# A decay ahead of two activation-table changes, in a shared PSUM bank, and C's transposes moved from slot 51 to slot 43

## The chip, the cores and the metric

The kernel runs on one core of one Trainium2 chip. The metric is the device time of one execution, in microseconds (us). The engines are called as the profile calls them: PE (TensorE, with PEld for its weight loads), DVE (VectorE), ACT (ScalarE), POOL (GpSimd) and SP (SyncE, which here only issues DMAs).

## What is computed

One Mamba layer with a feed-forward block, over 16 sequences of 2048 tokens with 256 features, in float32. The input is first group-normalised, and at the end it is added again. What matters here is the selective scan and what feeds it:

```python
xz = x @ in_proj_w.T + in_proj_b
xi, z = jnp.split(xz, 2, axis=-1)
xi = silu(conv(xi))
x_dbl = xi @ x_proj_w.T
dt, B, C = x_dbl[..., :16], x_dbl[..., 16:32], x_dbl[..., 32:]
delta = softplus(dt @ dt_proj_w.T + dt_proj_b)
def step(h, inp):
    d_t, B_t, C_t, u_t = inp
    dA = jnp.exp(d_t[..., None] * A)
    h = dA * h + (d_t * u_t)[..., None] * B_t[:, None, :]
    y = jnp.einsum('bdn,bn->bd', h, C_t)
    return (h, y)
y = ys + xi * Dp
y = y * silu(z)
h = layer_norm(h + y @ out_proj_w.T)
h = layer_norm(h + ffn2(relu(ffn1(h))))
```

There are 512 inner channels (4 blocks of 128 partitions) and 16 states, so a scan over one block of tokens is 4 x 16 = 64 independent scans.

## The kernel before

The tokens are cut into 64 **chunks** of 512, four to a sequence. A chunk that begins a sequence is called a start chunk (there are 16); its scans start from zero, the others from a carry. The program of every engine is written out by hand as periods of 64 **slots**, s = 0 to 63, one scan of the chunk c to a slot, and beside the scan of chunk c each slot holds pieces of other chunks: "front" (projections, convolution, softplus of chunk c+1), "back" (output projection and feed-forward of c-1), "end" (last norm of c-2), "early" (first transposes of c+2). There is no scheduler: each engine runs its list in the order of `period`, and semaphores hold it where data or a buffer is missing. An instruction that waits holds all that stand behind it on its engine.

What goes on in a slot:

- **ACT** writes dA, the decay exp(delta * A), with `decay` (L806) into a PSUM bank, one slot ahead of its scan. There are two decay banks, so the decay of scan s waits until scan s-2 is done.
- **POOL** multiplies delta * u by B (`times_b`, L954).
- **DVE** runs the scan (`scan`, L1116), which needs the decay and POOL's product. In odd slots it adds a product with C to y (`add_state`, L1129).
- **PE** transposes the four token blocks of a state n, one to a slot (`turn_h`, L519), after the four scans of that state, into two banks in turn. Two of the four results are scaled by C on DVE, two on ACT: `keep_tile` (L817) in slots 4n+6, and `scale_last_tile` (L824) in slots 4n+8. The transposes of later blocks wait until these have emptied their bank: in slots 4n+5 PE waits for `scale_last_tile` of the state before, in slots 4n+7 for `keep_tile` of the same state.

Three shared banks, FB0 to FB0+2, serve everything else, and a table, `BANK_USE`, says in which order the users take them: PE waits with `bank_free` until the user before has read its bank.

ACT changes its activation table three times in a period, to SiLU (`silu_u`, slot 36, L762 to L766), softplus (slot 51, L796 to L799) and SiLU again (`silu_z`, slot 58, L769 to L772), each time with a load, one activation of 2048 columns and a load back. `decay` stands first in each slot of ACT, `front_step` behind it.

The x-projection is on PE in slots 38 to 41 (`x_proj`, L486, which waits for `silu_u`); ACT copies its result in slot 42 (`keep_xd`, L778). From it PE makes the four blocks of delta's input in slots 43, 45, 47 and 49 (`dt_proj`, L504), which ACT copies in slots 44, 46, 48 and 50 (`keep_dt`, L793), and C's rows are transposed (`turn_c`, slot 51, L496) and copied in ACT's slot 53 (`keep_c`, L786). The first layer norm of chunk c-1 is in ACT's slots 40 and 41 (`norm`, L844); it needs a root that POOL works out in its slot 46 (`root`, L968 to L973), behind a product that waits for scan 38. The feed-forward stands on PE in slots 48 to 63 (L601, L614 to L620).

```python
def decay(c, s):
    n, j = s // JB, s % JB
    if s == 0:
        wait(act, sp_set, c, 1, 1)
    wait(act, scanned, c, STEPS, s - NDA + 1)
    act.activation(decay_bank(s), delta[:, par(c), j, :], ACT.Exp,
                   scale=a_neg[:, j, n:n + 1]).then_inc(da_set, 1)
```

## Time and profile before

| | |
|---|---|
| median of 3 runs | 8311.52 us (8310.77 to 8315.86) |
| the profiled execution, device time | 8314.13 us |
| its span in the trace | 8312.3 us |
| busy: DVE, PE, POOL, ACT | 7343.8, 7059.2, 6591.7, 6336.9 us |
| mean granted clock of PE | 0.939 of 2.4 GHz |
| scans (L1116) of 128x512 | 4096, 1270 ns with a carry, 1210 ns without |
| decays (L806) of 128x512 | 4096, 690 ns |
| table loads (L762, L766, L796, L799, L769, L772) | 64 each, 1283 ns |
| SiLU and softplus of 128x2048 | 64 of each of three, 1911 or 1912 ns |

A line of the timeline gives start, duration, engine, line, operation, tiles and count; in brackets the idle time of the engine just before it and what ended that. Lines of the same kind that follow each other are merged, so that "x2" means two instructions in the time given. Durations of neighbours overlap a little in the pipeline of an engine, so the cost of an instruction in a queue is read from start to start. A PE time is modelled at its end. The releaser of a wait is the one that came last by the semaphores' record, and it can be another than the one named.

### The profile page before, as it was taken

The numbers are of one execution on the slowest core, as the hardware profiler recorded it, in microseconds if no ns is written. First come the engines' busy times: TensorE is split into PE (matmuls) and PEld (weight loads), VectorE is DVE, ScalarE is ACT, GpSimd is POOL, SyncE is SP. The second block draws the span as 40 slices with busy tenths as digits, with TensorE's granted clock in tenths as the row PEclk, the third lists the DMA queues.
The fourth block names the chain that finished last, engine by engine and source line by source line (L and its number), as shares of the span: only waits on it lengthen the run. The fifth ranks groups of instructions, "written<-read, shape, count | busy, mean of one in ns | idle before, by whom it ended". The sixth has DMA issues, their size and how long they took to land.

```text
span 8312.3 us, 122937 instructions
## 1 busy us (share of the span) xinstructions
PE 7059.2 (85%) x39336; PEld 5065.6 (61%) x39336; DVE 7343.8 (88%) x9056; ACT 6336.9 (76%) x9556; POOL 6591.7 (79%) x6212
## 2 busy tenths in 40 slices
PE   5888888888888888888888888888888888888886
PEld 4566566666666666666665666666666666666655
DVE  5998998988988988988989989889889889889896
ACT  1778778778778778778777787787787787787874
POOL 1788888888878878888888888888788788888886
PEclk8899999999999999999999999999999999999998
DMA  6111111111111111111111111111111111111111
GB/s 190 43 44 51 48 44 51 48 43 51 48 43 49 46 47 48 44 50 48 45 49 48 43 50 48 43 50 48 43 49 45 47 48 44 49 48 45 49 45 32
DMA packets 489046, 416.05 MB, mean 50 GB/s; under 512 B 288834, under 2 KB 355779, under 8 KB 488404
## 3 DMA queue, kind: packets, MB, share of 16 engines
q1 hardware_dynamic: 488404, 408.19, 17.0%
q8 instruction: 317, 5.19, 0.3%
q14 instruction: 325, 2.66, 0.1%
HBM read 372.45 MB, written 35.65 MB: 49 GB/s over the span
## 4 chain that ended last, share of the span: by engine, by line
PE 27%; DVE 25%; issue 24%; ACT 18%; POOL 4%; DMA 1%; DVEq 1%; SPq 0%; ACTq 0%; POOLq 0%
DVE h L1116 11%; PE ps L519 7%; DVE y L1129 6%; PE ps L524 5%; ACT ps L806 4%; POOL dbu L954 3%; PE ps L601 3%; PE ps L581 2%; PE ps L476 2%; ACT hs L824 2%; ACT hs L817 2%; DVE st L1167 2%; DVE ps L1103 2%; PE ps L614 2%; DVE v L1103 1%
## 5 line engine op out<-in xcount | busy, mean ns | idle before, releaser
L954 POOL TENSOR_TENSOR dbu<-du,bb 128x512 f32<-128x512 f32 x4096 | 5155.0, 1276 | 1303.9 <-DVE h L1116 1294.0
L1116 DVE TENSOR_TENSOR_SCAN h<-ps,carry,dbu 128x512 f32<-128x512 f32 x3072 | 3834.5, 1270 | 450.5 <-ACT ps L806 303.3
L806 ACT ACTIVATE ps<-delta,a_neg 128x512 f32<-128x512 f32 x4096 | 2808.2, 690 | 1312.3 <-DVE h L1116 1302.5
L519 PEld LDWEIGHTS ps<-cst,h 128*128 128x128 f32 x16384 | 1997.7, 148 | 2394.3 <-issue 712.6
L519 PE MATMUL ps<-cst,h 128*128 128x128 f32 x16384 | 2670.6, 289 | 901.6 <-DVE y L1129 433.8
L1129 DVE SCALAR_TENSOR_TENSOR y<-ps,cs,y 128x512 f32<-128x512 f32 x1920 | 1397.5, 728 | 127.8 <-PE ps L519 126.5
L1116 DVE TENSOR_TENSOR_SCAN h<-ps,dbu 128x512 f32<-128x512 f32 x1024 | 1215.9, 1210 | 202.4 <-ACT ps L806 158.6
L524 PE MATMUL ps<-cst,hs 128*128 128x128 f32 x8192 | 1289.3, 289 | 51.3 <-ACT nrm L844 30.5
L476 PE MATMUL ps<-xn,w_in 128*128 128x512 f32 x2048 | 1131.0, 637 | 183.1 <-DVE v L1103 147.6
L524 PEld LDWEIGHTS ps<-cst,hs 128*128 128x128 f32 x8192 | 1032.3, 151 | 86.0 <-issue 84.7
L824 ACT ACTIVATE hs<-ps,cs 128x512 f32<-128x512 f32 x1024 | 690.4, 674 | 118.7 <-PE ps L519 118.5
L817 ACT ACTIVATE hs<-ps,cs 128x512 f32<-128x512 f32 x1024 | 690.7, 675 | 81.7 <-PE ps L519 80.1
L601 PE MATMUL ps<-h,w_f 128*128 128x512 f32 x1024 | 558.0, 629 | 0.9 <-ACT h L850 0.9
L614 PE MATMUL ps<-w_f,ff 128*128 128x256 f32 x2048 | 533.8, 383 | 0.8 <-ACT ff L856 0.8
L581 PE MATMUL ps<-w_out,u 128*128 128x256 f32 x2048 | 528.1, 381 | 0.8 <-DVE u L1153 0.8
L941 POOL TENSOR_TENSOR du<-delta,u 128x512 f32<-128x512 f32 x256 | 317.7, 1273 | 197.3 <-ACT delta L798 186.4
L476 PEld LDWEIGHTS ps<-xn,w_in 128*128 128x128 f32 x2048 | 335.7, 203 | 227.0 <-issue 168.4
L1103 DVE SCALAR_TENSOR_TENSOR ps<-xi,w_cv,ps 128x512 f32<-128x512 f32 x512 | 381.3, 745 | 44.2 <-ACT ps L752 8.8
L614 PEld LDWEIGHTS ps<-w_f,ff 128*128 128x128 f32 x2048 | 348.9, 190 | 38.1 <-ACT ff L856 1.6
L581 PEld LDWEIGHTS ps<-w_out,u 128*128 128x128 f32 x2048 | 350.2, 191 | 27.6 <-DVE u L1153 1.0
L529 PEld LDWEIGHTS ps<-u,d_diag 128*128 128x128 f32 x2048 | 288.4, 214 | 30.6 <-issue 30.6
L844 ACT ACTIVATE nrm<-ps,rt,rs 128x256 f32<-128x256 f32 x512 | 258.6, 557 | 62.3 <-POOL rt L973 62.3
(108 smaller groups left out, 7237.7 us busy)
## 6 DMA issues: line engine op xcount, KB each, us to landing
bb<-b_rows SPq DMA_DIRECT2D x1024, 256.0 KB, 3.1
xt<-in_x SPq DMA_DIRECT2D x64, 512.0 KB, 4.3
ff<-in_x SPq DMA_DIRECT2D x128, 256.0 KB, 4.0
out<-xt SPq DMA_DIRECT2D x128, 256.0 KB, 4.2
u<-in_x SPq DMA_DIRECT2D x8, 2048.0 KB, 8.1
sz<-in_x SPq DMA_DIRECT2D x8, 2048.0 KB, 10.9
b_rows<-xd SPq DMA_DIRECT2D x64, 32.0 KB, 3.2
w_in<-in_win_t SPq DMA_DIRECT2D x1, 1024.0 KB
```

The lines of the kernel that those rows point to most:

```text
L476: mm = pe.matmul(bank("front", g), w_in[:, f, j * P:(j + 1) * P], xn[:, par(c), f, :], start=(f == 0), stop=(f == FB - 1))
L519: mm = pe.transpose(turned_bank(i)[:, j * P:(j + 1) * P], state(c, n)[:, j, q * P:(q + 1) * P], ident)
L524: return pe.matmul(dst[:, j * P:(j + 1) * P], src[:, j * P:(j + 1) * P], ident, is_transpose=True, start=first, stop=False, skip_group_che ...
L581: pe.matmul(dst[:, r * DM:(r + 1) * DM], u[:, par(c), j, q * P:(q + 1) * P], w_out[:, j, :], start=(j == 0), stop=False)
L601: mm = pe.matmul(back_bank(K_FF1 + m), w_f1[:, f, m * P:(m + 1) * P], h1[:, f, :], start=(f == 0), stop=(f == FB - 1))
L614: pe.matmul(dst[:, r * DM:(r + 1) * DM], ff[:, m, q * P:(q + 1) * P], w_f2[:, m, :], start=(m == 0), stop=False)
L806: act.activation(decay_bank(s), delta[:, par(c), j, :], ACT.Exp, scale=a_neg[:, j, n:n + 1]).then_inc(da_set, 1)
L817: act.activation(hs2[:, a % NKEPT, :], turned_bank(1), ACT.Identity, scale=cs[:, par(c), TURN[1], n:n + 1]).then_inc(kept_tile, 1)
L824: act.activation(hs[:, n % 2, :], turned_bank(Q - 1), ACT.Identity, scale=cs[:, par(c), Q - 1, n:n + 1]).then_inc(scaled, 1)
L954: pool.tensor_tensor(dbu[:, n % 2, j, :], du[:, j, :], bb[:, a % NBB, :], ALU.mult).then_inc(dbu_set, 1)
L1116: dve.tensor_tensor_scan(state(c, n)[:, j, :], decay_bank(s), dbu[:, n % 2, j, :], 0.0 if at_start(c) else carry[:, n, j:j + 1], ALU.mult, ...
L1129: dve.scalar_tensor_tensor(out=dst, in0=src, scalar=cn, in1=dst, op0=ALU.mult, op1=ALU.add).then_inc(summed, 1)
```

## The change

A third bank for a decay twice in a period. The decay of scan 38 goes into shared bank FB0+1 ("guest" 0), which `keep_o` has left in slot 34 and the x-projection takes in slot 38; it is issued in slot 36, right behind the decay of scan 37 and ahead of the change to SiLU. The decay of scan 53 goes into the same shared bank ("guest" 1), which `keep_dt` leaves in slot 50, and is issued in slot 51 ahead of the change to softplus. Behind each guest the next two decays are issued a slot earlier than before (scans 39 and 40 in slots 37 and 38; 54 and 55 in slots 52 and 53); the third is in its old place, so ACT's slots 39 and 54 have no decay. The two decay banks are counted without the guests. So that the bank is free from slot 50 on, `turn_c` moves from slot 51 to slot 43, ahead of `dt_proj`, into bank FB0+0, and `keep_c` from slot 53 to slot 43. The x-projection now waits for scan 38, and the third burst (slot 54) for scan 53 in place of `keep_c`.

```diff
+GUESTS = (38, 53)
...
-G_XT, G_XI, G_Z, G_XD, G_DT, G_C = 0, 2, 6, 10, 11, 15
+G_XT, G_XI, G_Z, G_XD, G_C, G_DT = 0, 2, 6, 10, 11, 12
...
         def decay_bank(s):
-            return ps[:, DA0 + s % NDA, :]
+            if s in GUESTS:
+                return shared_bank("guest", GUESTS.index(s))
+            return ps[:, DA0 + (s - sum(g < s for g in GUESTS)) % NDA, :]
+
+        def decay_before(s):
+
+            for _ in range(NDA):
+                s -= 1
+                while s in GUESTS:
+                    s -= 1
+            return s
+
+        def decay_slot(s):
+            return s - LEAD - any(g <= s <= g + NDA for g in GUESTS)
...
-                     ("end", E_N3T + 1, 1), ("front", G_XD, 1), ("burst", 1, 2), ("front", G_DT, 1),
+                     ("end", E_N3T + 1, 1), ("guest", 0, 1), ("front", G_XD, 1), ("burst", 1, 2), ("front", G_C, 0), ("front", G_DT, 1),
...
-                     ("back", K_FF1, 2), ("front", G_DT + 3, 1), ("back", K_FF1 + 1, 0), ("front", G_C, 1),
+                     ("back", K_FF1, 2), ("front", G_DT + 3, 1), ("back", K_FF1 + 1, 0), ("guest", 1, 1),
...
+            def guest_read(k, c):
+                wait(pe, scanned, c, STEPS, GUESTS[k] + 1)
...
+                if s == 43: turn_c(c)
                 if s in DT_AT: dt_proj(c, DT_AT.index(s))
-                if s == 51: turn_c(c)
...
-                wait(act, scanned, c, STEPS, s - NDA + 1)
+                if s not in GUESTS:
+                    wait(act, scanned, c, STEPS, decay_before(s) + 1)
+                elif s == GUESTS[0]:
+                    if exists(after(c, -2)):
+                        wait(act, o_set, after(c, -2), FB, FB)
+                    if exists(after(c, 1)):
+                        wait(act, z_set, after(c, 1), JB, JB)
+                else:
+                    wait(act, scanned, c, STEPS, GUESTS[0] + 1)
+                    if exists(after(c, 1)):
+                        wait(act, dt_set, after(c, 1), JB, JB)
...
-                if s == 53: keep_c(c)
+                if s == 43: keep_c(c)
...
-                    if s + LEAD < STEPS and "scan" in parts: decay(c, s + LEAD)
+                    for t in range(s + LEAD, min(s + LEAD + 2, STEPS)):
+                        if decay_slot(t) == s and "scan" in parts: decay(c, t)
```

The order of the instructions, at the three places of which the prediction speaks; line numbers are each kernel's own (the decay is L806 before and L834 after).

ACT in slots 35 to 40, before: decays 36 and 37, `scale_last_tile`, the change to SiLU and back, then decay 38.

```order
L806 ACTIVATE ps<-delta,a_neg 128x512 x2
L824 ACTIVATE hs<-ps,cs 128x512
L762 ACT_TABLE_LOAD
L765 ACTIVATE u<-v 128x2048
L766 ACT_TABLE_LOAD
L806 ACTIVATE ps<-delta,a_neg 128x512
L730 ACTIVATE xres<-xn 128x512
L806 ACTIVATE ps<-delta,a_neg 128x512
L817 ACTIVATE hs<-ps,cs 128x512
L806 ACTIVATE ps<-delta,a_neg 128x512
L730 ACTIVATE xres<-xn 128x512
```

The same place in the changed kernel:

```order
L834 ACTIVATE ps<-delta,a_neg 128x512 x3
L852 ACTIVATE hs<-ps,cs 128x512
L780 ACT_TABLE_LOAD
L783 ACTIVATE u<-v 128x2048
L784 ACT_TABLE_LOAD
L834 ACTIVATE ps<-delta,a_neg 128x512
L748 ACTIVATE xres<-xn 128x512
L834 ACTIVATE ps<-delta,a_neg 128x512
L845 ACTIVATE hs<-ps,cs 128x512
L748 ACTIVATE xres<-xn 128x512
```

Decay 38 has gone ahead of the loads, and the first decay behind them is that of scan 39; up to `keep_tile` (L817, now L845) as many instructions stand behind the reload as before.

PE in slots 42 to 44 of the changed kernel: the transposes of the state, two groups of transposes back, then C's (L514, L496 before) ahead of `dt_proj`.

```order
L537 MATMUL ps<-cst,h 128x128 x4
L542 MATMUL ps<-cst,hs 128x128 x8
L537 MATMUL ps<-cst,h 128x128 x4
L542 MATMUL ps<-cst,hs 128x128 x4
L514 MATMUL ps<-cst,xd 128x16 x4
L522 MATMUL ps<-xd,w_dt 128x512
L537 MATMUL ps<-cst,h 128x128 x4
```

And ACT in slots 42 to 44 of the changed kernel: `keep_tile`, `keep_xd`, a decay, `keep_c`, a decay, `scale_last_tile`, `keep_dt`.

```order
L845 ACTIVATE hs<-ps,cs 128x512
L796 ACTIVATE xd<-ps 112x512
L834 ACTIVATE ps<-delta,a_neg 128x512
L804 ACTIVATE cs<-ps 128x64
L834 ACTIVATE ps<-delta,a_neg 128x512
L852 ACTIVATE hs<-ps,cs 128x512
L811 ACTIVATE delta<-ps 128x512
```

Before, the four small transposes stood on PE in slot 51 and nothing was between the two decays on ACT; now ACT's copy of C waits for PE within the same slot.

ACT in slots 50 to 54, before: `keep_ff`, the last `keep_dt`, decay 52, the change to softplus and back, decay 53, `scale_last_tile`.

```order
L856 ACTIVATE ff<-ps,b_f 128x512
L793 ACTIVATE delta<-ps 128x512
L806 ACTIVATE ps<-delta,a_neg 128x512
L796 ACT_TABLE_LOAD
L798 ACTIVATE delta<-delta 128x2048
L799 ACT_TABLE_LOAD
L806 ACTIVATE ps<-delta,a_neg 128x512
L824 ACTIVATE hs<-ps,cs 128x512
L856 ACTIVATE ff<-ps,b_f 128x512
L806 ACTIVATE ps<-delta,a_neg 128x512
L786 ACTIVATE cs<-ps 128x64
```

The same place in the changed kernel:

```order
L884 ACTIVATE ff<-ps,b_f 128x512
L811 ACTIVATE delta<-ps 128x512
L834 ACTIVATE ps<-delta,a_neg 128x512 x2
L814 ACT_TABLE_LOAD
L816 ACTIVATE delta<-delta 128x2048
L817 ACT_TABLE_LOAD
L834 ACTIVATE ps<-delta,a_neg 128x512
L852 ACTIVATE hs<-ps,cs 128x512
L884 ACTIVATE ff<-ps,b_f 128x512
L834 ACTIVATE ps<-delta,a_neg 128x512
```

One decay more stands ahead of the change to softplus; behind the reload there is still one decay ahead of `scale_last_tile` (L824, now L852).

## Rows read from the trace of the kernel before

**Rows 1.** The page, part 1: busy time, share and instructions of each engine.

```profile
PE 7059.2 (85%) x39336; PEld 5065.6 (61%) x39336; DVE 7343.8 (88%) x9056; ACT 6336.9 (76%) x9556; POOL 6591.7 (79%) x6212
```

**Rows 2.** Waits over the whole span: engine, line, releaser: total, times, longest.

```profile
ACT ps L806 <- DVE h L1116: 1302.5, 1744, 2.4
...
DVE h L1116 <- ACT ps L806: 461.9, 410, 37.6
```

**Rows 3.** Timeline of DVE, chunk 31: slots 37, 38, 53, 57 and 60.

```profile
4155.93 0.37 DVE L1172 BATCH_NORM_AGGREGATE mv<-st 128x2 f32<-128x6 f32 x4
4158.23 2.46 DVE L1116 TENSOR_TENSOR_SCAN h<-ps,carry,dbu 128x512 f32<-128x512 f32 x2 [1.93 <-ACT ps L806]
...
4185.23 1.28 DVE L1116 TENSOR_TENSOR_SCAN h<-ps,carry,dbu 128x512 f32<-128x512 f32 x1 [3.47 <-ACT ps L806]
...
4193.37 0.75 DVE L1129 SCALAR_TENSOR_TENSOR y<-ps,cs,y 128x512 f32<-128x512 f32 x1 [0.83 <-PE ps L519]
...
4202.10 1.28 DVE L1116 TENSOR_TENSOR_SCAN h<-ps,carry,dbu 128x512 f32<-128x512 f32 x1 [2.74 <-PE ps L519]
```

**Rows 4.** Timeline of ACT, chunk 31, slots 36 to 38: from the load to `keep_tile`.

```profile
4152.92 1.28 ACT L762 ACT_TABLE_LOAD   x1
...
4157.43 0.69 ACT L806 ACTIVATE ps<-delta,a_neg 128x512 f32<-128x512 f32 x1
...
4158.58 0.67 ACT L806 ACTIVATE ps<-delta,a_neg 128x512 f32<-128x512 f32 x1
4159.19 0.67 ACT L817 ACTIVATE hs<-ps,cs 128x512 f32<-128x512 f32 x1
```

**Rows 5.** Timeline of PE, chunk 31, slots 39, 41 and 43.

```profile
4159.91 0.66 PE L519 MATMUL ps<-cst,h 128*128 128x128 f32 x4 [1.89 <-ACT hs L817]
...
4163.96 0.63 PE L524 MATMUL ps<-cst,hs 128*128 128x128 f32 x4 [0.56 <-ACT nrm L844]
...
4167.60 1.12 PE L504 MATMUL ps<-xd,w_dt 17*128 17x512 f32 x2
```

**Rows 6.** Timeline of ACT, chunk 31, slots 40, 42 and 43 with 44.

```profile
4162.80 1.02 ACT L844 ACTIVATE nrm<-ps,rt,rs 128x256 f32<-128x256 f32 x2 [0.62 <-POOL rt L973]
...
4166.40 0.61 ACT L778 ACTIVATE xd<-ps 112x512 f32<-112x512 f32 x1
4166.88 1.32 ACT L806 ACTIVATE ps<-delta,a_neg 128x512 f32<-128x512 f32 x2
```

**Rows 7.** Timeline of ACT, chunk 31, slots 50 to 52.

```profile
4176.96 0.69 ACT L806 ACTIVATE ps<-delta,a_neg 128x512 f32<-128x512 f32 x1 [0.48 <-DVE h L1116]
...
4178.73 0.59 ACT L793 ACTIVATE delta<-ps 128x512 f32<-128x512 f32 x1
...
4179.92 1.28 ACT L796 ACT_TABLE_LOAD   x1
...
4185.07 0.67 ACT L824 ACTIVATE hs<-ps,cs 128x512 f32<-128x512 f32 x1
```

**Rows 8.** Timeline of PE, chunk 31, slots 51 to 53.

```profile
4181.66 0.42 PE L496 MATMUL ps<-cst,xd 16*128 16x16 f32 x4
4182.00 0.66 PE L519 MATMUL ps<-cst,h 128*128 128x128 f32 x4
...
4185.79 0.96 PE L519 MATMUL ps<-cst,h 128*128 128x128 f32 x4 [2.27 <-ACT hs L824]
```

**Rows 9.** Timeline of ACT, chunk 31, slots 58 and 59 with 60.

```profile
4196.05 0.69 ACT L817 ACTIVATE hs<-ps,cs 128x512 f32<-128x512 f32 x1 [1.24 <-PE ps L519]
...
4201.27 1.30 ACT L806 ACTIVATE ps<-delta,a_neg 128x512 f32<-128x512 f32 x2
```

**Rows 10.** PE in slots 53 to 56 of chunks 29 and 31: stretch, length, busy, clock.

```profile
3933.76:3941.77 8.01, 8.01 (x45) 1.00 0.10 33
4185.79:4195.36 9.57, 9.57 (x45) 0.82 0.08 29
```

**Rows 11.** Timeline of ACT, chunk 32, a start chunk: the last `keep_dt`, slot 50.

```profile
4304.02 0.60 ACT L793 ACTIVATE delta<-ps 128x512 f32<-128x512 f32 x1 [0.36 <-PE ps L504]
```

More of the change, by code:

```diff
@@ L368, in layer_kernel @@
         BANK_OF = {(kind, k): b for kind, k, b in BANK_USE}
-        assert len(BANK_OF) == GF + GB - 1 + GE + 1 + BURSTS
+        assert len(BANK_OF) == GF + GB - 1 + GE + 1 + BURSTS + len(GUESTS)
         def shared_bank(kind, k):
@@ L415, in front_read @@
                     wait(pe, xd_set, c, 1, 1)
-                elif k < G_C:
+                elif k == G_C:
+                    wait(pe, cs_set, c, 1, 1)
+                else:
                     wait(pe, dt_set, c, JB, k - G_DT + 1)
-                else:
-                    wait(pe, cs_set, c, 1, 1)
             def end_read(k, c):
@@ L441, in burst_read @@
                 wait(pe, flushed, c, BURSTS, k + 1)
-            READ = {"early": front_read, "front": front_read, "back": back_read, "end": end_read, "burst": burst_read}
-            OFFSET = {"early": 2, "front": 1, "burst": 0, "back": -1, "end": -2}
+            def guest_read(k, c):
+                wait(pe, scanned, c, STEPS, GUESTS[k] + 1)
+            READ = {"early": front_read, "front": front_read, "back": back_read, "end": end_read, "burst": burst_read,
+                    "guest": guest_read}
+            OFFSET = {"early": 2, "front": 1, "burst": 0, "guest": 0, "back": -1, "end": -2}
             def bank_free(kind, k, c):
@@ L804, in decay @@
                     wait(act, sp_set, c, 1, 1)
-                wait(act, scanned, c, STEPS, s - NDA + 1)
+                if s not in GUESTS:
[5 more added lines that the diff above has]
+                        wait(act, z_set, after(c, 1), JB, JB)
+                else:
+                    wait(act, scanned, c, STEPS, GUESTS[0] + 1)
+                    if exists(after(c, 1)):
+                        wait(act, dt_set, after(c, 1), JB, JB)
                 act.activation(decay_bank(s), delta[:, par(c), j, :], ACT.Exp,
```

## The prediction

> **What bounds the kernel now.** I read the page first, then the waits, then the timeline of one chunk on every engine. The page has no engine at its limit: DVE is busiest with 88%, PE follows with 85% [rows 1]. The waits show a loop: ACT's decays wait for DVE's scans (two banks, so the decay of scan s waits for scan s-2), and in some places DVE's scans wait for ACT's decays [rows 2]. The timeline tells where. In chunk 31 DVE stands still for 1.93 us ahead of scan 38, 3.47 us ahead of scan 53 and 2.74 us ahead of scan 60 [rows 3], each time while ACT changes its table. The last of the three is put down to PE, but the transposes that scan 60 needs are those of slot 55, long done; the row to look at is the decay that ACT issues at 4201.27 after its reload [rows 9], 0.83 us ahead of the scan. At scan 38 that distance is 0.80 us, from 4157.43 to 4158.23 [rows 3, 4].
>
> So the table changes bound DVE. But DVE is not what the end of a chunk hangs on between the second and the third change. There PE stands for 2.27 us in slot 53, until `scale_last_tile` (L824) comes from ACT after the softplus [rows 7, 8]; from there it works without a gap, 9.57 us busy in 9.57 us up to slot 57 [rows 10]. `keep_tile` of slot 58 has waited 1.24 us for that PE [rows 9], and the third table change stands right behind it on ACT. DVE meanwhile waits for PE (0.83 us at slot 57, [rows 3]). The path is thus: softplus, L824, PE's slots 53 to 57, third change, scan 60, then DVE to the end of the chunk. What counts is when L824 comes, not how far DVE has got.
>
> **The change part by part**, in chunk 31, each time against now.
>
> First guest. One decay more stands ahead of the load. In ACT's queue a decay costs 0.61 us, from 4158.58 to 4159.19 [rows 4]. Scan 38 no longer waits and starts when DVE is ready, about 0.3 us after the aggregates at 4155.93, so 4156.2 in place of 4158.23 [rows 3]. Scan 39 now meets the reload: its decay starts at 4157.43 + 0.61, its scan 0.80 later, at 4158.84. Now it starts half-way through the pair, at about 4159.43. DVE gains some 0.6 us here, not 1.93. `keep_tile` (4159.19) has as many instructions behind the reload as before and comes 0.61 later, and so does PE's slot 39, which waits for it (4159.91, [rows 4, 5]).
>
> The early scan 38 lets POOL make its root about 2 us earlier, and the wait of 0.62 us ahead of `norm` goes [rows 6]. ACT's later decays come about 0.7 earlier, those of scans 42 to 44 included. PE's gap of 0.56 ahead of L524, which was a wait for the same `norm`, goes too [rows 5]: PE, 0.6 late, is spared the gap and its pick-up, and enters slot 42 some 0.2 earlier than now.
>
> C's transposes. `turn_c` costs PE 0.34 us from start to start, 4181.66 to 4182.00 [rows 8]. In slot 51 that was free, since PE waits 2.27 us at slot 53 anyway. In slot 43 it stands at about 4167.60 - 0.2 = 4167.4 and ends 0.42 later, at 4167.8; `dt_proj` behind it comes about 0.1 later than now. `keep_c` on ACT stands behind the decay at 4166.88 - 0.7, which takes 0.69 and is over at 4166.9, and waits 0.9 us for PE. That is the added wait: behind it stand the decay of scan 45 and `keep_dt`, and DVE and PE wait for them. The decay comes at about 4167.9; now it is the second of the pair at 4166.88 [rows 6], at 4167.5. DVE keeps 0.3 to 0.4 of its lead. For the wait the trace has no row. From below it is nothing (ACT arrives after PE), from above 0.9 and the 0.6 by which PE was late at slot 39, 1.5; I take 0.9, by the rows of the two queues.
>
> Slots 44 to 50. The last `keep_dt` (4178.73, [rows 7]) starts now when ACT gets to it. The decay two places ahead waits 0.48 for DVE, so DVE's lead could bring it 0.3 to 0.4 forward; but it also needs PE's last `dt_proj`, and PE, with C's transposes in front, comes no earlier than now. Between nothing and 0.4 I take 0.2 earlier.
>
> Second guest. Again 0.61 on ACT, ahead of the softplus: its load starts 0.61 - 0.2 = **0.4 later** than 4179.92, and L824 (4185.07) and PE's slot 53 (4185.79) with it [rows 7, 8]. Scan 53 starts some 3.8 us earlier, at once after scan 52, and scan 54 about 1.2 earlier (a scan and an `add_state`, less one decay). But PE carries the path from here, later by 0.4, and DVE's lead becomes a longer wait at slots 55 to 60. So does the whole rest of the chunk.
>
> Start chunks are worse. In chunk 32 the last `keep_dt` already waits 0.36 us for PE [rows 11], because the scans without a carry leave PE no slack. There the 0.61 of `keep_tile` and the 0.34 of `turn_c` pass through: 0.95, and with the guest's 0.61 some 1.6 us.
>
> At nothing I cost the other index changes, the x-projection's wait for scan 38 (over at about 4157.5; the projection moves by 0.5 into a gap of 1.89, [rows 5]) and the third burst's wait for scan 53, which is over before PE's slot 53. Without the gap the first would cost PE 0.5.
>
> Sum. 62 of 64 periods have both the scans and the front that the change touches: 47 x 0.4 + 15 x 1.6 = 43 us. On the profiled execution's 8314.1 this is **8357 us**; the median of the runs is 2.6 lower, the span 1.8. From below, if PE did not hold `keep_dt` and DVE's whole 0.7 reached slot 51, a chunk would lose nothing, 8308 to 8314; from above, 1.6 in every one of 62 is 99 us, 8413. I take the sum, nearest to the rows of both kinds of chunk.
>
> **The rivals.** *Faster.* DVE's gaps are the limit, and a third bank fills part of them: 0.6 + 1.2 us in 62 periods, 110 us, 8204. It decides if PE reaches slot 57 earlier; the busiest engine being DVE [rows 1] speaks for it, PE's 9.57 us without a gap [rows 10] and `keep_tile`'s wait for it [rows 9] against. This is what a rule of the Trainium skill would have: by "Perfetto Trace Analysis", section "Optimization Strategy", bubbles that come back on the engine that should be saturated can mean that the next tile finds no SBUF or PSUM. The trace agrees that the bubbles come back and that decays wait for banks, but not that DVE ends the chain there.
>
> *No change.* ACT arrives at the softplus 0.6 earlier and the guest is paid for: 8308 to 8330. ACT's wait of 0.48 for DVE at slot 50 [rows 7] speaks for it, PE's last `dt_proj` against.
>
> *Slower still, by PE's clock.* In slots 53 to 56 PE took 8.01 us at a granted clock of 1.00 in chunk 29, and 9.57 at 0.82 in chunk 31, where part of the stretch was at 1.2 in place of 2.4 GHz [rows 10]; it had stood still for 2.27 us just ahead [rows 8]. The change makes this pause some 0.7 us longer (0.34 and 0.4), and the one ahead of slot 39, after which the clock was full, about as long as now but later. If the clock falls there too, slots 39 to 43 take up to 1.56 us longer, just where `keep_c` and `keep_dt` wait: in half the periods 48 us more, 8405; in all 8454.
>
> That the change does not do what it says, with the guests held behind a wait, has no chance of its own: they wait for copies that ACT itself has made before, and the order has them ahead of the loads.
>
> **How the numbers follow.** Forecast 0.62, no change 0.16, faster 0.12, slower still 0.10. The range leaves out the faster case, the lower edge of no change and most of the slowest: 8308 to 8405; the forecast's own range is 8325 to 8405. About 0.2% (16.6 us) is what a measurement of this kernel can tell from no change, 8295 to 8328. Faster: 0.12 and 0.01 of the no-change case, 0.13. Same: 0.15 of that case and 0.02 of the forecast's low end, 0.17. Slower: 0.60 and 0.10, 0.70.
>
> **What would show it.** In the changed profile: no idle time ahead of scan 38, about 1.4 us ahead of scan 39; none ahead of scan 53, about 2.5 ahead of scan 54; a wait of ACT's `keep_c` for PE, around 0.9 us a period; none of `norm` for POOL; PE's wait for `scale_last_tile` at slot 53 near 3.0 in place of 2.27, and longer waits of DVE for PE at slots 55 to 59. Periods longer by about 0.4 us, start chunks by more. I am wrong if PE's slot 53 comes no later after scan 0 than now, or if the stretch from there to slot 57 gets shorter.

## The result, and the profile after

The change makes the kernel slower by 0.6%: a median of 8366.0 us (8363.9 to 8369.6, 4 runs) against 8311.2 us (8290.8 to 8315.9), ratio 1.0058, 95% interval 1.0046 to 1.007. The prediction had 8357 us and "slower" as its likeliest case. The profiled execution took 8369.57 us (span 8367.8), 55.4 us more than that of before.

The page, part 1, of the changed kernel: no engine does noticeably more work than before [rows 1]; the time is in waits.

```profile
PE 7071.0 (85%) x39336; PEld 5066.6 (61%) x39336; DVE 7363.1 (88%) x9056; ACT 6327.8 (76%) x9556; POOL 6603.7 (79%) x6212
```

The waits over the whole span. The loop between decays and scans is as before [rows 2], with DVE's waits for decays 58 us shorter (461.9 to 404.4). What has come in their place are waits that go through PE: PE waits longer for `scale_last_tile` (now L852), DVE's `add_state` (L1158) longer for PE, and `keep_c` (L804) waits for C's transposes, which it did not before. The waits of `norm` for POOL are down from 68 to 6 in 64 chunks.

```profile
ACT ps L834 <- DVE h L1145: 1308.0, 1737, 2.4
...
DVE h L1145 <- ACT ps L834: 404.4, 464, 35.7
PEld ps L537 <- ACT hs L852: 358.6, 388, 4.6
DVE y L1158 <- PE ps L537: 227.4, 219, 2.4
...
ACT cs L804 <- PE ps L514: 62.1, 64, 1.4
...
ACT nrm L872 <- POOL rt L1002: 42.6, 6, 14.6
```

The first two of these waits in the kernel before:

```profile
PEld ps L519 <- ACT hs L824: 265.9, 309, 3.9
...
DVE y L1129 <- PE ps L519: 126.5, 127, 2.4
```

Timeline of DVE, chunk 31, whose scan 0 starts at 4120.22 (4082.16 before): slots 38 and 39, 53 to 60.

```profile
4194.50 1.25 DVE L1145 TENSOR_TENSOR_SCAN h<-ps,carry,dbu 128x512 f32<-128x512 f32 x1
4197.13 1.28 DVE L1145 TENSOR_TENSOR_SCAN h<-ps,carry,dbu 128x512 f32<-128x512 f32 x1 [1.38 <-ACT ps L834]
...
4218.30 2.45 DVE L1145 TENSOR_TENSOR_SCAN h<-ps,carry,dbu 128x512 f32<-128x512 f32 x2
...
4223.65 1.28 DVE L1145 TENSOR_TENSOR_SCAN h<-ps,carry,dbu 128x512 f32<-128x512 f32 x1 [2.26 <-ACT ps L834]
...
4227.87 0.75 DVE L1158 SCALAR_TENSOR_TENSOR y<-ps,cs,y 128x512 f32<-128x512 f32 x1 [1.17 <-PE ps L537]
...
4236.41 0.75 DVE L1158 SCALAR_TENSOR_TENSOR y<-ps,cs,y 128x512 f32<-128x512 f32 x1 [1.25 <-PE ps L537]
...
4240.50 1.28 DVE L1145 TENSOR_TENSOR_SCAN h<-ps,carry,dbu 128x512 f32<-128x512 f32 x1 [2.74 <-PE ps L537]
```

The guests do what they were built for: scan 38 no longer waits (1.93 before, [rows 3]), and scan 53, second of the pair at 4218.30, starts at once (3.47 before). The gaps are 1.38 us ahead of scan 39 and 2.26 ahead of scan 54 instead. But what DVE gained is gone again by scan 56, which starts 0.39 us later after scan 0 than before: in slot 55 `add_state` now waits 1.17 us for PE. The waits for PE behind it, 0.79 us in slot 57 (not shown) and 1.25 in slot 59, were there before (0.83, [rows 3], and 1.25), and the gap of 2.74 us ahead of scan 60 is the same to the last digit.

Timeline of ACT, chunk 31: slots 36 and 38 (load and `keep_tile`), 43 (`keep_c`), 50 to 52 (last `keep_dt`, decays 52 and 53, softplus, L852), 58 (`keep_tile`).

```profile
4191.81 1.28 ACT L780 ACT_TABLE_LOAD   x1
...
4198.10 0.67 ACT L845 ACTIVATE hs<-ps,cs 128x512 f32<-128x512 f32 x1
...
4205.92 0.23 ACT L804 ACTIVATE cs<-ps 128x64 f32<-128x64 f32 x1 [0.76 <-PE ps L514]
...
4216.53 0.59 ACT L811 ACTIVATE delta<-ps 128x512 f32<-128x512 f32 x1
4217.01 1.31 ACT L834 ACTIVATE ps<-delta,a_neg 128x512 f32<-128x512 f32 x2
4218.34 1.28 ACT L814 ACT_TABLE_LOAD   x1
...
4223.48 0.67 ACT L852 ACTIVATE hs<-ps,cs 128x512 f32<-128x512 f32 x1
...
4234.46 0.69 ACT L845 ACTIVATE hs<-ps,cs 128x512 f32<-128x512 f32 x1 [1.24 <-PE ps L537]
```

Counted from scan 0, the last `keep_dt` starts at 96.31 us (4216.53 - 4120.22), 0.26 earlier than before (4178.73 - 4082.16 = 96.57, [rows 7]); the softplus load behind the extra decay at 98.12, 0.36 later (97.76); L852 0.35 later. `keep_tile` of slot 58 waits the same 1.24 us for PE [rows 9].

Timeline of PE, chunk 31: slots 39, 43, 53 and 57.

```profile
4198.82 0.66 PE L537 MATMUL ps<-cst,h 128*128 128x128 f32 x4 [1.83 <-ACT hs L845]
...
4205.47 0.23 PE L514 MATMUL ps<-cst,xd 16*128 16x16 f32 x1
4205.48 0.69 PE L522 MATMUL ps<-xd,w_dt 17*128 17x512 f32 x1
4205.56 0.33 PE L514 MATMUL ps<-cst,xd 16*128 16x16 f32 x3
4206.02 0.59 PE L522 MATMUL ps<-xd,w_dt 17*128 17x512 f32 x1
...
4224.21 1.12 PE L537 MATMUL ps<-cst,h 128*128 128x128 f32 x4 [3.38 <-ACT hs L852]
...
4233.76 0.66 PE L537 MATMUL ps<-cst,h 128*128 128x128 f32 x4
```

PE's wait in slot 53 has grown from 2.27 to 3.38 us [rows 8]. The slot starts 103.99 us after scan 0 (103.63 before), and slot 57 follows 9.55 us later (9.57, [rows 10]). So chunk 31 is longer by 0.35 us, and all of it is in when slot 53 starts.

Windows of PE: slots 53 to 56 of chunk 31, then slots 39 to 42 of chunk 31 and of chunk 33; length, busy, granted clock.

```profile
4224.21:4233.76 9.55, 9.55 (x44) 0.82 0.09 29
4198.82:4204.51 5.69, 5.69 (x35) 1.00 0.53 131
4448.60:4456.40 7.80, 7.80 (x34) 0.72 0.43 103
```

The last two rows are the part that chunk 31 does not show: the same slots take 5.69 us in one chunk and 7.80 in another, at a mean granted clock of 1.00 and 0.72, so part of the longer stretch was at 1.2 GHz.

Over the 60 periods of chunks 2 to 61 (scan 0 to the next scan 0, from the timelines), the sum goes from 7559.0 to 7611.0, so 52.0 of the 55 us. I cut each period at the starts of PE's slots 53 and 57. Normal chunks are those that are not start chunks, and a clock is counted as low where its mean over the stretch is under 0.99. Means in us:

| | normal chunks (45) | start chunks (15) |
|---|---|---|
| scan 0 to slot 53 | 103.77 to 104.54, +0.77 | 102.18 to 102.65, +0.47 |
| softplus load after scan 0 | 97.90 to 98.67, +0.77 | 96.31 to 96.78, +0.47 |
| slots 53 to 56 | 9.32 to 9.51, +0.19 | 9.02 to 9.12, +0.10 |
| slot 57 to the next scan 0 | 13.43 both | 13.19 both |
| low clock in slots 53 to 56 | 38 to 45 chunks | 10 to 11 |
| low clock in slots 39 to 42 | 1 to 14 chunks | 12 to 7 |

0.96 x 45 + 0.57 x 15 = 51.8 us. Two things stand in it: slot 53 follows the softplus load exactly, and from slot 57 on nothing changes. The +0.77 has two kinds of chunks: in 31 with the full clock in slots 39 to 42, slot 53 comes at 103.90 (+0.13), in the other 14 at 105.95 (+2.1 against those 31).

The low clock of these 14 does not begin in slot 39. In slot 38, which ends with the pause ahead of slot 39, it was low in 14 normal chunks before and is in 18 after. What has changed is where it ends: before, it was back at 2.4 GHz by slot 39 in 13 of the 14, after only in 4 of the 18. Windows of PE in the kernel before, slot 38 and slots 39 to 42 of chunk 30:

```profile
4029.09:4032.93 3.84, 3.56 (x10) 0.57 0.01 4
4032.93:4039.97 7.04, 6.07 (x35) 1.00 0.16 45
```

### The profile page after: what moved, and what is told of

Read it like the earlier page. It is cut to its first block, busy times and chain, and to the rows that moved or that the text cites. A ratio compares the mean times of both kernels' runs of the same rounds, so it can differ in the third digit from the quotient of the medians.

```text
span 8367.8 us, 123061 instructions
## 1 busy us (share of the span) xinstructions
PE 7071.0 (85%) x39336; PEld 5066.6 (61%) x39336; DVE 7363.1 (88%) x9056; ACT 6327.8 (76%) x9556; POOL 6603.7 (79%) x6212
## 4 chain that ended last, share of the span: by engine, by line
PE 28%; issue 25%; DVE 25%; ACT 19%; DMA 1%; DVEq 1%; POOL 1%; SPq 0%; ACTq 0%; POOLq 0%
DVE h L1145 11%; PE ps L537 8%; DVE y L1158 6%; PE ps L542 5%; ACT ps L834 5%; PE ps L619 3%; PE ps L599 2%; PE ps L504 2%; ACT hs L845 2%; PE ps L494 2%; ACT hs L852 2%; DVE st L1196 2%; DVE ps L1132 2%; PE ps L632 2%; DVE v L1132 1%
## 5 line engine op out<-in xcount | busy, mean ns | idle before, releaser
L834 ACT ACTIVATE ps<-delta,a_neg 128x512 f32<-128x512 f32 x4096 | 2806.8, 691 | 1314.7 <-DVE h L1145 1308.0
L1158 DVE SCALAR_TENSOR_TENSOR y<-ps,cs,y 128x512 f32<-128x512 f32 x1920 | 1398.9, 729 | 228.1 <-PE ps L537 227.4
L852 ACT ACTIVATE hs<-ps,cs 128x512 f32<-128x512 f32 x1024 | 692.5, 676 | 132.2 <-PE ps L537 129.7
L845 ACT ACTIVATE hs<-ps,cs 128x512 f32<-128x512 f32 x1024 | 692.3, 676 | 102.8 <-PE ps L537 80.7
L504 PE MATMUL ps<-u,w_x 128*112 128x512 f32 x512 | 309.7, 692 | 29.3 <-DVE h L1145 25.3
```

The costliest lines, as they stand in the source:

```text
L845: act.activation(hs2[:, a % NKEPT, :], turned_bank(1), ACT.Identity, scale=cs[:, par(c), TURN[1], n:n + 1]).then_inc(kept_tile, 1)
L852: act.activation(hs[:, n % 2, :], turned_bank(Q - 1), ACT.Identity, scale=cs[:, par(c), Q - 1, n:n + 1]).then_inc(scaled, 1)
L1158: dve.scalar_tensor_tensor(out=dst, in0=src, scalar=cn, in1=dst, op0=ALU.mult, op1=ALU.add).then_inc(summed, 1)
```

## The experiments

Line numbers and names are the changed kernel's. Every ratio is to the kernel before, run on the same chip in between.

**C's move alone.** Both guests out, of `BANK_USE` too; `turn_c` and `keep_c` stay in slot 43.

```diff
-GUESTS = (38, 53)
+GUESTS = ()
...
```

> C's transposes and copy in slot 43, no guests. Theory A (the guests' decays ahead of the table changes make scale_last_tile late, and PE's clock falls in slots 39 to 43): C alone costs next to nothing, 0 to 0.2 us a period, 8311 to 8324. Rival B (the copy of C waits for PE on ACT and that wait is the loss; the guests help DVE and only give less than C's move takes): most of the 55 us or more is here, 8350 to 8400.

8316.9 us, 0.9995 (0.9986 to 1.0004): no difference. PE's slots 43 to 51 take 0.42 us less (15.41 to 14.99 in the chunks with full clock in slots 39 to 42), as C's transposes have left slot 51, and the pause ahead of slot 53 is longer by about as much (0.50), 2.27 to 2.77. The move is paid from a pause and costs nothing.

**The first guest alone.** Decay 38 as in the change, C back in slots 51 and 53. With an odd number of guests in a chunk the two decay banks are counted on from chunk to chunk.

```diff
-GUESTS = (38, 53)
+GUESTS = (38,)
...
-            return ps[:, DA0 + (s - sum(g < s for g in GUESTS)) % NDA, :]
+            return ps[:, DA0 + (s - sum(g < s for g in GUESTS) - c[1] * len(GUESTS)) % NDA, :]
...
-                if s == 43: turn_c(c)
                 if s in DT_AT: dt_proj(c, DT_AT.index(s))
+                if s == 51: turn_c(c)
...
-                if s == 43: keep_c(c)
+                if s == 53: keep_c(c)
```

> The guest of scan 38 alone, C in its old slots 51 and 53. Theory A: ACT is at the softplus 0.3 us earlier in chunks where PE's clock stays full, PE's slots 39 to 43 at half clock cost 2 us in about a third of the chunks and 0.6 in start chunks: 8305 to 8345, with the periods in two groups 2 us apart by that clock. Rival B: faster than before, by 0.6 us a period, about 8275.

8306.1 us, 0.9981 (0.9972 to 0.999): a little faster. Of the 45 normal chunks 23 keep the full clock in slots 39 to 42 and take 124.96 us, less than before (126.51); 22 do not and take 127.04. In the 23, PE's slot 53 comes 0.70 us earlier than in the chunks of before that kept the clock there (103.05 against 103.75 after scan 0), in the 22 it comes 1.26 later, and over all 45 chunks 0.24 later (103.77 to 104.01): up to slot 53 the guest's gain is taken back by the clock. What this run gains lies in slots 53 to 56, 0.78 us on average (9.32 to 8.54), where the clock is low in 15 of the 45 chunks in place of 38. Why it falls less often there no run shows.

**The second guest alone**, with C in slot 43; the first is out of `BANK_USE` too, and the decay banks are counted on as in the run above.

```diff
-GUESTS = (38, 53)
+GUESTS = (53,)
...
```

> The guest of scan 53 alone, with C in slot 43. Theory A: the decay of 0.61 us ahead of the softplus goes to scale_last_tile and PE one for one, 62 x 0.6 = 38 us, 8340 to 8355, and PE's clock in slots 39 to 43 is as in the kernel before. Rival B: DVE's 1.2 us a period are worth something, faster than the kernel with C alone by up to 75 us.

8385.8 us, 1.0081 (1.0067 to 1.0094): slower than the whole change, and 31 us above the 8340 to 8355 that I expected, which had the decay's 0.6 us in every period, but no longer stretch behind slot 53. Timeline of PE, chunk 31, slot 53, in this kernel:

```profile
4228.88 1.06 PE L537 MATMUL ps<-cst,h 128*128 128x128 f32 x4 [3.38 <-ACT hs L852]
```

Against C's move alone, slot 53 comes later by 0.61 us in normal chunks, one decay in ACT's queue [rows 4], and by 0.83 in start chunks: 0.61 x 45 + 0.83 x 15 = 39.9 us. The stretch from slot 53 to 57 is longer by 0.46 and 0.54 (9.38 to 9.84, 8.92 to 9.46), by a lower clock: 28.8 us (in chunk 30, for one, 10.55 us at a mean clock of 0.74). Together 68.7 of the 68.8 us by which the 60 periods differ. The whole loss of the change is the second guest's; the first takes some of it back (0.9981 x 1.0081 = 1.0062, and 1.0058 was measured), again in slots 53 to 56 (9.84 to 9.51 and 9.46 to 9.12) and not by an earlier slot 53 in normal chunks (104.39 to 104.54).

**The pause ahead of slot 53 filled.** Three more copies of a feed-forward matmul of slot 52, each overwritten by the next, so that PE has 2.6 us less to stand still. The output is not touched.

```diff
                 mm = pe.matmul(back_bank(K_FF1 + m), w_f1[:, f, m * P:(m + 1) * P], h1[:, f, :],
...
+                for _ in range(3 if (m, f) == (2, 0) else 0):
+                    pe.matmul(back_bank(K_FF1 + m), w_f1[:, f, m * P:(m + 1) * P], h1[:, f, :], start=True, stop=True)
```

> The changed kernel, with three more copies of one feed-forward matmul of slot 52 (the first half of the third block of ffn1, written again over itself) to keep PE at work while it waits for scale_last_tile in slot 53. Theory A with the clock in it: the granted clock in slots 53 to 56 is 1.00 in all chunks, the stretch takes 8.0 us in place of 9.5, 1.5 us less in some 50 chunks: 8280 to 8300. If the clock is not what makes that stretch long, or the matmuls only come in PE's way: 8366 or more.

8306.4 us, 0.9985 (0.9976 to 0.9994), 60 us less than the change. Timeline and window of PE, chunk 31, slots 52 and 53 and 53 to 56:

```profile
4187.90 2.74 PE L620 MATMUL ps<-h,w_f 128*128 128x512 f32 x6
4190.47 1.02 PE L621 MATMUL ps<-h,w_f 128*128 128x512 f32 x2
4192.29 0.66 PE L537 MATMUL ps<-cst,h 128*128 128x128 f32 x4 [0.80 <-ACT hs L854]
```

```profile
4192.29:4200.18 7.89, 7.89 (x45) 1.00 0.10 33
```

With a pause of 0.80 us the clock stays at 2.4 GHz in all 60 chunks, and the stretch takes 7.89 us in place of 9.55. That is 1.66 x 56 chunks = 93 us; some 33 come back in slots 39 to 42, where the clock is now low in 36 of 45 normal chunks (14 in the change). This is why it fell short of the 8280 to 8300 that I expected.

**The pause ahead of slot 39 filled**, with two more copies of the first matmul of the x-projection, in slot 38; the output is not touched.

```diff
                 mm = pe.matmul(bank("front", G_XD)[0:96 + R, :], w_x[:, j, :], u[:, par(c), j, :],
...
+                for _ in range(2 if j == 0 else 0):
+                    pe.matmul(bank("front", G_XD)[0:96 + R, :], w_x[:, j, :], u[:, par(c), j, :], start=True, stop=True)
```

> The changed kernel, with two more copies of the first x-projection matmul in slot 38, written over itself, to keep PE at work in its pause ahead of slot 39. Theory A with the clock in it: the periods of 128.8 us or more (15 of the 62 in the changed kernel) are gone, and so are most slow stretches of slots 39 to 43 in start chunks: 30 to 40 us less, 8320 to 8340. If the clock there is not what makes these periods longer: 8366 or more, with the long periods still there.

8344.5 us, 1.0028 (1.0018 to 1.0038): 22 us less than the change, a near miss of the 8320 to 8340. The clock is full in slots 39 to 42 of all 60 chunks, but slot 53 of the normal chunks comes no earlier on average (104.52 after scan 0, 104.54 in the change). The timeline of PE in slot 38 shows why; first chunk 29, then chunk 31:

```profile
3925.62 3.37 PE L505 MATMUL ps<-u,w_x 128*112 128x512 f32 x4 [0.45 <-DVE h L1147]
...
4181.01 1.94 PE L505 MATMUL ps<-u,w_x 128*112 128x512 f32 x4 [0.45 <-DVE h L1147]
```

The same four matmuls take 3.37 us in one chunk and 1.94 in the other: the clock has fallen already by then, with a wait of 1.85 us ahead of slot 38, and the added matmuls pass at the low clock. Slot 39 starts more than 79.0 us after scan 0 in 27 of 45 normal chunks (none in the change), and 0.67 us later on average, 79.15 for 78.48, which is about what slots 39 to 42 have become shorter by (6.34 to 5.65). The low stretch was moved, not removed. What was gained is in slots 53 to 56, where ten normal chunks keep the full clock, and in the start chunks (124.13 from 124.96 us).

**`keep_c` one slot later**, so that it finds C's transposes done.

```diff
+                if s == 44: keep_c(c)
                 if s in (44, 46, 48, 50): keep_dt(c, (s - 44) // 2)
...
-                if s == 43: keep_c(c)
```

> The changed kernel with ACT's copy of C one slot later, behind scale_last_tile, so that ACT does not wait for PE's transposes ahead of the decay of scan 45. If the added wait of 0.76 us is on the path to the softplus: up to 0.4 us less a period, 8340 to 8355. If it is taken up by the wait for DVE at slot 50: 8360 to 8370, with only DVE's idle time ahead of scan 45 gone.

8358.7 us, 1.0047 (1.0035 to 1.006), an interval that overlaps the change's, and a time between the two that I expected. The lines view of this kernel, `keep_c`: total busy, mean, idle time ahead.

```profile
L804 ACT ACTIVATE cs<-ps 128x64 f32<-128x64 f32 x64 | 15.6, 244 | 2.2 <-PE ps L514 0.5
```

The 62.1 us of waiting are gone, and the time is the same within what can be told. The trace tells more: PE's slot 53 comes 0.21 us earlier after scan 0 in normal chunks, with a full clock in slots 39 to 42 (103.90 to 103.69) as with a low one (105.95 to 105.74), and no earlier in start chunks. So some 0.2 us of the added wait, about 0.97 us a chunk, was on the path, 9 us in 45 chunks; the rest was off it. (The two kernels also differ in how often the clock is low, so the medians do not show the 9 us by themselves.)

**The softplus one slot later**, in the changed kernel: decay 54, `scale_last_tile` and `keep_ff` go ahead of it. If PE's slot 53 is the path, this takes the wait out of it.

```diff
-                if s == 51: softplus(c)
+                if s == 52: softplus(c)
```

> The changed kernel with the softplus moved on ACT from slot 51 to slot 52, behind scale_last_tile and keep_ff. Theory A (the path is softplus, scale_last_tile, PE's slots 53 to 57, third table change): PE's slot 53 no longer waits for the softplus, slot 57 comes some 3 us earlier, although the softplus itself starts 1.8 us later: 8140 to 8220. Rival B (DVE's gaps for decays are the limit): the softplus ends 1.8 us later, so does the decay of scan 55, and the time is the same or up to 110 us longer.

8204.0 us, 0.9857 (0.9844 to 0.9871), 162 us less than the change. Timeline of ACT, chunk 31:

```profile
4130.84 1.92 ACT L834 ACTIVATE ps<-delta,a_neg 128x512 f32<-128x512 f32 x3
4132.67 0.69 ACT L852 ACTIVATE hs<-ps,cs 128x512 f32<-128x512 f32 x1
4133.40 0.69 ACT L884 ACTIVATE ff<-ps,b_f 128x512 f32<-128x512 f32 x1
4134.10 1.28 ACT L814 ACT_TABLE_LOAD   x1
```

and of PE, slots 53 and 55, and DVE, scans 55 and 60:

```profile
4135.79 0.60 PE L537 MATMUL ps<-cst,h 128*128 128x128 f32 x4
...
4139.97 0.66 PE L537 MATMUL ps<-cst,h 128*128 128x128 f32 x4 [1.85 <-ACT hs L845]
```

```profile
4139.42 1.28 DVE L1145 TENSOR_TENSOR_SCAN h<-ps,carry,dbu 128x512 f32<-128x512 f32 x1 [3.01 <-ACT ps L834]
...
4151.35 1.28 DVE L1145 TENSOR_TENSOR_SCAN h<-ps,carry,dbu 128x512 f32<-128x512 f32 x1 [2.74 <-PE ps L537]
```

PE passes slot 53 without a wait, 101.5 us after scan 0 (4135.79 - 4034.28), and stands for 1.85 us in slot 55, with the full clock behind it. DVE's gap ahead of scan 55 is *longer* (3.01 against 2.26 ahead of scan 54), and the period is 2.7 us shorter all the same: from scan 53 to 60 the change also held DVE in waits for PE, and these are nearly gone (0.55 us in place of 1.17, 0.79 and 1.25).

In all 60 chunks of this run the clock is full in slots 53 to 56. But that is not the whole gain: with the pause ahead of slot 53 filled it was full there as well, and those 60 periods are 107 us longer than these (7557.2 against 7450.2).

**The same in the kernel before**: softplus in slot 52, no guests, C in slots 51 and 53.

```diff
-                if s == 51: softplus(c)
+                if s == 52: softplus(c)
```

> The kernel before with the same move of the softplus, no guests, C in its old slots. Theory A: the same gain without a third bank, 8120 to 8220, although DVE's gap ahead of scan 54 (it is there in place of 53) stays as long as it was. Rival B: no gain, since DVE waits as long as before: 8310 or more.

8285.0 us, 0.9957 (0.9943 to 0.9971), a gain of 0.4% where I had expected 8120 to 8220 us. Timelines of chunk 31, DVE at scan 54 and PE at slot 54:

```profile
4178.68 2.46 DVE L1116 TENSOR_TENSOR_SCAN h<-ps,carry,dbu 128x512 f32<-128x512 f32 x2 [4.33 <-ACT ps L806]
```

```profile
4178.86 0.63 PE L524 MATMUL ps<-cst,hs 128*128 128x128 f32 x4 [2.27 <-ACT cs L786]
```

Without a guest the whole table change falls on DVE, 4.33 us, and PE's third burst now waits 2.27 us for `keep_c`, which stands behind the softplus. Both are what the change's second part removes.

**The second guest alone, with C in slot 43 and the softplus in slot 52.**

```diff
-GUESTS = (38, 53)
+GUESTS = (53,)
...
-                if s == 51: softplus(c)
+                if s == 52: softplus(c)
```

> The guest of scan 53 alone, C in slot 43, and the softplus in slot 52. Theory A (a guest helps where nothing that PE waits for stands behind it): the second guest is worth some 60 us against the kernel before with the softplus in slot 52 (8285), 8200 to 8245, though in slot 51 it cost 66. If the move of the softplus gives its gain whatever the guests do: 8275 to 8295.

8200.0 us, 0.9859 (0.9843 to 0.9876). The same guest with the same move of C that made the kernel 66 us slower ahead of the softplus in slot 51 makes it 85 us faster than the run above with the softplus in slot 52 (82 by the two ratios). How much of that is the guest and how much C's move was not taken apart. By the traces the 60 periods differ by 76 us: 44 of them are there when PE's slot 53 starts, ahead of which C's move counts too, and 33 come in slots 53 to 56. The first guest adds nothing to it (8204.0 with both).

**A third guest**, on top of the change with the softplus in slot 52: decay 60 in slot 58, ahead of the third table change, in FB0+0, which `keep_ff` leaves and for which the decay waits; the decay banks are counted on as above.

```diff
-GUESTS = (38, 53)
+GUESTS = (38, 53, 60)
...
-                     ("back", K_FF1 + 2, 2), ("back", K_FF1 + 3, 0), ("burst", 2, 1),
+                     ("back", K_FF1 + 2, 2), ("back", K_FF1 + 3, 0), ("guest", 2, 0), ("burst", 2, 1),
...
```

> The changed kernel with the softplus in slot 52 and a third guest: the decay of scan 60, issued in slot 58 ahead of the change to SiLU, in shared bank FB0+0, which is free between the last ff copy and the second half of ffn2. Theory A (behind the third table change the path is DVE, and ACT has nothing there that PE waits for): DVE's 2.74 us ahead of scan 60 go and 1.5 come back ahead of scan 61, 1.2 us less a period: 8110 to 8150. If the decay ahead of the change costs its 0.61 as the second guest did in slot 51: 8204 to 8245.

8168.1 us, 0.9819 (0.9805 to 0.9834): 36 us less, about half of what I had expected. Timeline of DVE, chunk 31, from scan 60 to scan 1 of the next:

```profile
4131.92 1.27 DVE L1148 TENSOR_TENSOR_SCAN h<-ps,carry,dbu 128x512 f32<-128x512 f32 x1
4134.32 0.76 DVE L1199 BATCH_NORM_STATS2 st<-ps 128x6 f32<-128x256 f32 x2 [1.13 <-PE ps L638]
...
4142.70 1.22 DVE L1148 TENSOR_TENSOR_SCAN h<-ps,dbu 128x512 f32<-128x512 f32 x1 [1.42 <-POOL dbu L986]
```

The 2.74 us ahead of scan 60 are gone; 1.13 come back at once in a wait for PE's feed-forward, and the mean gap ahead of scan 1 grows from 0.50 to 1.31 us, put down in this row to POOL's product. Normal chunks are 0.91 us shorter (124.76 to 123.85), start chunks no shorter at all (122.40 and 122.41).

**The third guest and the filled pause ahead of slot 39 together.**

> The same with two more copies of the first x-projection matmul in slot 38 to keep PE at work ahead of slot 39. Theory A with the clock in it: no more slow stretch in slots 39 to 43, 20 to 45 us less than the kernel with the third guest, 8070 to 8125. If PE's clock there no longer matters: within 10 us of it.

8149.2 us (8145.1 to 8152.2), 0.9799 (0.9784 to 0.9813): the fastest version, 2.0% faster than the kernel before and 2.6% than the change. It takes 19 us less than the run above, just short of the 20 to 45 that I expected. The two profiled runs are only 6 us apart (8157.3 and 8151.4), so the traces do not show where the 19 come from. Its edit is the sum of the two diffs and the softplus in slot 52.

## Why the prediction was right

**What bounds the kernel** held at every step. The path was said to be softplus, `scale_last_tile`, PE's slots 53 to 57, third change, scan 60, and DVE to the end. Slot 53 moved with the softplus load (+0.77 and +0.77, +0.47 and +0.47 in the table), and the time from slot 57 to the next scan 0 stayed at 13.43 and 13.19. Taking the softplus out of that path gave 162 us, though it left DVE a longer gap.

**First guest.** Right in kind: no gap ahead of scan 38, 1.38 us ahead of scan 39 where about 1.4 was said, no steady wait of `norm`. PE's gap of 0.56 in slot 41 [rows 5] is gone too: slots 39 to 42 take 5.69 us where the clock is full, and 6.68 before. PE's slot 39 starts 0.63 us later in the mean of the normal chunks (77.85 to 78.48 after scan 0), for 0.61. Chunk 31 has 0.85 there, as this run's chunk 31 comes 0.24 late to it by a low clock in slots 20 to 22.

**C's transposes.** The 0.34 us that they were to cost PE in slot 43 are not there (below). `keep_c` does wait: 0.76 in chunk 31, 62.1 / 64 = 0.97 on average, for 0.9 predicted. Of this some 0.2 us reaches slot 53 in a normal chunk, as `keep_c` in slot 44 shows; what stands behind the rest is not needed in time.

**The second guest** is the term that decides, and in chunk 31 it is right to some hundredths: the last `keep_dt` 0.26 earlier (0.2 said), a decay of 0.61, the load 0.36 later (0.4), slot 53 0.36 later (0.4), the period 0.35. Scan 53 starts 3.81 us earlier (3.8 said) and scan 54 1.49 (1.2 said, though the terms given for it, 1.28 + 0.75 - 0.61, come to 1.42). That chunk 31 fits so well is in part luck, as it came 0.24 us late to slot 39: in the 31 chunks of full clock the last `keep_dt` starts 0.48 earlier on average (96.71 to 96.23), and 0.61 - 0.48 = 0.13 is what slot 53 shows there. The upper bound of 0.4 that I set on this gain, by PE's last `dt_proj` with C's transposes in front, was too low, as these cost PE nothing. PE's pause in slot 53 was to be 3.0 us and is 3.38: PE gets there 0.75 us earlier (100.61 after scan 0 for 101.36 in chunk 31) where I had counted the 0.34 of `turn_c` alone.

**Where the sum went wrong, twice.** The start-chunk term, 1.6 us, measured 0.57. The step that failed is "the 0.61 of `keep_tile` and the 0.34 of `turn_c` pass through". It was read from chunk 32, whose last `keep_dt` waits 0.36 us for PE [rows 11], and the wait was put down to scans that leave PE no slack. But chunk 32 is one of 12 start chunks whose clock was low in slots 39 to 42 before the change; in the other three, of which chunk 28 is one, the same wait is 0.04 us. Windows of PE in the kernel before, slots 39 to 42 of chunks 32 and 28:

```profile
4284.83:4292.20 7.37, 7.37 (x34) 0.77 0.28 69
3783.32:3789.93 6.61, 6.00 (x34) 1.00 0.17 50
```

So it is mostly the clock that left PE short there. Where it was low, slot 53 came 102.30 us after scan 0 (12 chunks), and where it still is, at 103.50 (7 chunks): 1.20 later, the 0.61 of `keep_tile` and the guest's 0.61, without the 0.34. Where it was full, slot 53 came at 101.72 (3 chunks), and where it is now, at 101.91 (8): about 0.2 later. That 7 chunks are low in place of 12 brings the mean down to 0.47. Why fewer are low is open.

The normal term, 0.4, measured 0.96: 0.13 at slot 53 where slots 39 to 42 kept the clock, 2.1 more in the 14 chunks of 45 that lost it, and 0.19 in slots 53 to 56. 0.4 x 47 + 1.6 x 15 = 43 was said; 0.96 x 45 + 0.57 x 15 = 52 came. (By the program 63 periods have both the scans and the front, not 62: chunk 0's has them too.) The total is as near as it is because the two errors have opposite signs.

**The rivals.** *Slower still, by PE's clock* came true in part. I priced it for slots 39 to 43 at up to 1.56 us in half of the periods; it was about 2.1 in 14 of 45 normal chunks, while start chunks there got better (12 to 7). The other half of it, that the longer pause would cost something at slot 53 itself, I did not price: 38 of 45 chunks were already low there, so at 1.56 a fall 7 x 1.56 = 11 us were left in normal chunks, and 8.6 came (0.19 x 45). That price is no upper bound: with the second guest alone 15 of the 45 took 10.55 to 10.87 us there. *Faster*, by DVE's gaps, is ruled out for this order, where they shrank by 58 us of waiting and the time grew; but its mechanism is real and waits behind the other one: with the softplus in slot 52, guest 53 and C's move are worth 85 us, and a third guest 36. The rule that I quoted with it from the Trainium skill ("Perfetto Trace Analysis", "Optimization Strategy", on bubbles that come back) names what DVE waited for: with one bank more scan 38 waits no longer, where it had waited 1.93 us. That this is worth time it does not say, and here it was only with PE's wait out of the way. The same page of the Trainium skill says, under "Optimizing Scalar/DVE Operations", that an engine that is not saturated and causes bubbles on others may gain by breaking its instructions up; the trace agrees with the first half (ACT is 76% busy, and PE waits 3.38 us for it), and here setting the long one back behind a short one was enough; no run broke it up. *No change* fell with the last `keep_dt`: it came 0.26 earlier in chunk 31, where the guest's 0.61 was to be covered.

What stays open: why the clock is still low in slot 39 in just these 14 chunks. No run kept it up there from slot 37 on; the one that filled slot 38 came too late in most chunks.

## What to carry to other kernels

A buffer more ahead of a long operation shortens the gap of the engine that it feeds, and delays everything that stands behind that operation in the same queue by what it costs to fill it. So ask first which of the instructions behind it somebody waits for longest; set the long operation behind that one, and only then add the buffer: the same decay, with C's move both times, cost 66 us in one order and gave 85 in the other. And look at each class of chunk and at the clock in each apart: one well-read chunk gave the mechanism, but not the mean, and chunk 32, read without its clock, gave a wrong cause.

## What the runs showed of the hardware that I had not expected

**Small transposes beside another matmul.** In slot 43 C's four transposes (16 rows) start at 4205.47 and run between the two matmuls of `dt_proj` (17 rows) that start at 4205.48; all six are over at 4206.61 (4206.02 + 0.59), 1.14 us after the first started. `dt_proj` alone took 1.12 [rows 5], and C's transposes alone 0.34 from start to start [rows 8]. The ends of PE's rows are modelled, but the starts say the same: from the start of slot 43's work to that of slot 44 it takes 2.03 us in this chunk, and 2.06 before without C's transposes (4168.65 - 4166.59). The cost of a piece of PE's work read in one place did not carry over to another.

**The clock.** After pauses of 2.27 us in slot 53 the clock fell in 38 of 45 normal chunks, after 3.38 us in all 45, after 0.80 in none. The length of the pause alone does not settle it: with only the first guest the pause was 2.13 and the clock fell in 15 of 45; with slot 38 filled it was 3.38 and 10 of 45 kept the full clock; and with the softplus in slot 52 each of the 60 chunks has 1.85 us of pause ahead of slot 55 and full speed in slots 55 and 56, while with slot 38 filled the clock was low within slot 38 in 27 of 45, behind 1.85 us of pause as well. A fall costs 1.56 us in slots 53 to 56 in most chunks (9.57 against 8.01, [rows 10]), more in some (10.55 in chunk 30 of the second guest alone), and about 2.1 in slots 39 to 42 (7.80 against 5.69). Matmuls whose result nobody reads, in a pause that PE has anyway, bought 60 us at slot 53 and 22 at slot 39.
